# Query stacks a quarter block behind their products, and the first queries inside the last keys block

## The edit

Five things are changed at once.

- In the query phase, half 0's product of block b+3 stands at the end of block b (it stood in the first quarter of block b+1), and half 1's product stands in the first quarter of the block (it stood in the second), on all engines. VectorE's two stacks stand directly behind its maximum in quarters 0 and 1.
- Block 0's queries are made in the last keys block, each half in a bank of its own, and its features alternate between the two PSUM pairs. Block 1's queries stand in the last tile but one, also in two banks, and its first two features behind the last tile.
- VectorE has a body of its own for the last keys block, with the choice of experts in quarter 0, ranks, slots and the first part of the tables in quarter 1, the second part in quarter 2.
- ScalarE's conversions of the expert weights stand in keys blocks 2, 3 and 4 instead of the last.
- The low half of the first layer's weights and the sum of two biases are made by GpSimd in keys blocks 4 to 9, instead of by VectorE behind the keys phase.

```diff
 # TensorE, query phase
                     if i == 0:
                         if pb:
                             sum_up(pb, 1)
                         if nnb:
-                            queries(nnb, 0)
-                    if i == 1:
-                        if pb:
-                            turn_sums(pb, 1)
-                        if nnb:
                             queries(nnb, 1)
+                    if i == 1 and pb:
+                        turn_sums(pb, 1)
...
                         if pb:
                             project(pb)
+                        if nnnb:
+                            queries(nnnb, 0)
 # ScalarE, query phase
-                    if i < NH and nnb:
-                        queries_high(nnb, i)
+                    if i == 0 and nnb:
+                        queries_high(nnb, 1)
+                    if i == 3 and nnnb:
+                        queries_high(nnnb, 0)
 # VectorE, query phase
                     if i == 0:
+                        if nnb:
+                            qstack(nnb, 0)
                         if pb:
                             reciprocals(pb, 0)
                         if ppb:
                             residual(ppb)
-                        if nnb:
-                            qstack(nnb, 0)
...
                     if i == 1:
+                        if nnb:
+                            qstack(nnb, 1)
                         if nb:
                             query_max_high(nb)
                             query_max_low(nb)
                         if pb:
                             reciprocals(pb, 1)
-                        if nnb:
-                            qstack(nnb, 1)
-                        if pb:
                             divide(pb, 1)
 # TensorE, keys phase
+            def first_queries(a):
+                if a == 0:
+                    pe.wait_ge(w_late, 16 * len(late))
+                    pe.wait_ge(xT_all_kept, 1)
+                    pe.wait_ge(kst_ready, NBLK)
+                else:
+                    pe.wait_ge(rank_ready, NBLK)
+                mm(first_ps[a], wq_sb[:, a], xnT_all[:, 0], start=True, stop=True).then_inc(qT_done, 1)
+
+            def first_features(t):
+                pe.wait_ge(qst_ready, NH)
+                if t < 2:
+                    pe.wait_ge(dp_free, 2 + BT * NBLK - 1 + t)
+                else:
+                    pe.wait_ge(qmx_step, t - 1)
+                features(pair[t % 2], stack[:, 0], t).then_inc(qf_done, 1)
...
             kv(end, BT - 2)
+            pe.wait_ge(s_const, 3)
+            first_features(0)
             kv(end, BT - 1)
+            first_features(1)
+            first_features(2)
             turn_kv(NB - 1)
+            first_features(3)
...
 # TensorE, tiles phase
+                if j.n == TILES - 2:
+                    pe.wait_ge(h_ready[1], TILES - 1)
+                    pe.wait_ge(xT_all_kept, NBLK)
+                    queries(block_at(1), 0)
+                    queries(block_at(1), 1)
                 result(j, own)
...
+            query_features(after(z), 0)
+            turned_features(z, 0)
+            query_features(after(z), 1)
+            queries(after(z, 2), 0)
 # VectorE, last keys block
+            def last_body(b):
+
+                for s in range(BT):
+                    key_maximum(b, s)
+                    key_max_high(b, s)
+                    key_max_low(b, s)
+                    if s == 0:
+                        values(b, 1)
+                        for n in range(CHOOSE):
+                            choose(b, n)
+                    if s == 1:
+                        ranks(b)
+                        for n in range(3):
+                            slots(b, n)
+                        steps_per_expert()
+                    if s == 2:
+                        tables()
 # ScalarE, keys phase
-                    if type(b.n) is int and b.n == NBLK - 1 and s == BT - 1:
-                        experts_weights()
+                    if 2 <= b.n <= 4 and s == BT - 1:
+                        experts_weights(b.n - 2)
 # GpSimd, keys phase
+                if 4 <= b.n < 8:
+                    first_layer_low(b.n - 4)
+                if 8 <= b.n < 10:
+                    biases(b.n - 8)
```

More of the change, by code:

```diff
@@ L229, in favor_moe_block @@
         mtq = qb[:, 0:BW // 2].bitcast(F16)
+        first_ps, second_ps = [xk[:, :], vb[:, :]], [qb[:, :], bank[1]]
         bias_ps = totals[0][:, 0:2 * NB * NH].rearrange("p (b a o) -> p b a o", a=NH, o=2)
@@ L515, in batch_take, with experts_weights @@
                 last.then_inc(kv_taken, 1)
[L517 to L522, removed]
+            def experts_weights(part):
+                if part == 0:
+                    act.wait_ge(w_late, 16 * len(late))
+                    nc.scalar.activation(w1_hi[:], w1_sb[:], ACT.Copy, scale=W_SCALE).then_inc(whi_done, 1)
+                elif part == 1:
+                    act.wait_ge(whi_done, 1)
+                    nc.scalar.activation(w1_sb[:], w1_sb[:], ACT.Copy, scale=W_SCALE).then_inc(whi_done, 1)
+                else:
+                    nc.scalar.activation(b1_sb[:], b1_sb[:], ACT.Copy, scale=W_SCALE)
+                    nc.scalar.activation(w2_sb[:], w2_sb[:], ACT.Copy, scale=1 / W_SCALE).then_inc(w_ready, 1)
             def body(b):
@@ L541, in body, with queries_high @@
                         keep_xT_all(nb)
+            def queries_high(b, a):
+                act.wait_ge(qT_done, NH * b.n + a + 1)
+                src = qb[:, :]
+                if type(b.n) is int and b.n < 2:
+                    src = first_ps[a] if b.n == 0 else second_ps[a]
+                nc.scalar.activation(part_hi[:, a], src, ACT.Identity, scale=low_rows[:, 0:1],
+                                     bias=bq_low[:, a:a + 1]).then_inc(qhi_done, 1)
             keep_xT(block_at(0))
@@ L600, in qbody @@
             def qbody(b):
-                pb, nb, nnb = before(b), after(b), after(b, 2)
+                pb, nb, nnb, nnnb = before(b), after(b), after(b, 2), after(b, 3)
                 for i in range(2 * NH):
-                    query_exps(b, i)
+                    if i or not (type(b.n) is int and b.n == 0):
+                        query_exps(b, i)
                     if i == 0 and pb:
                         keep_sums(pb, 1)
-                    if i < NH and nnb:
-                        queries_high(nnb, i)
+                    if i == 0 and nnb:
+                        queries_high(nnb, 1)
+                    if i == 3 and nnnb:
+                        queries_high(nnnb, 0)
                     if i == 2:
@@ L627, in _ @@
             kv_of(0, 0)
+            keep_max(z)
             def tile_high(j):
@@ L653, in _ @@
             over_tiles(act, tile_body, 2, experts_two(ACTIVATION))
-            over_blocks(act, qbody, 2, NQ + 1, NQ)
+            query_exps(z, 0)
+            queries_high(after(z, 2), 0)
+            over_blocks(act, qbody, 3, NQ + 1, NQ)
             end = block_at(NBLK - 1)
@@ L816, in _, with steps_per_expert @@
             ends = rank[:, (NBLK - 1) % PER, BT]
-            def tables():
+            def steps_per_expert():
                 dve.wait_ge(rank_ready, NBLK)
@@ L833, in tables @@
                 add_up(over[:], sums)
+            def tables():
                 ts(steps_of[:], steps_of[:], -float(TR), ALU.mult, float(REGION), ALU.add)
@@ L843, in tables, with qstack @@
                                                op0=ALU.mult, op1=ALU.add).then_inc(tab_ready, 1)
+            def qstack(b, a):
+                dve.wait_ge(qhi_done, NH * b.n + a + 1)
+                src = qb[:, :]
+                if type(b.n) is int and b.n < 2:
+                    src = first_ps[a] if b.n == 0 else second_ps[a]
+                nc.vector.scalar_tensor_tensor(out=stack[:, b.q, a], in0=src, scalar=bq_sb[:, a:a + 1], in1=part_hi[:, a],
+                                               op0=ALU.add, op1=ALU.subtract).then_inc(qst_ready, 1)
+            def last_body(b):
[14 more added lines that the diff above has]
+                        tables()
             def body(b):
                 nb, nnb = after(b), after(b, 2)
+                if not nb:
+                    last_body(b)
+                    return
                 for s in range(BT):
@@ L923, in _, with query_maximum @@
             nc.vector.tensor_tensor(out=scores[:, 0], in0=top_all[:, 1], in1=top_all[:, 0], op=ALU.subtract).then_inc(routed, 1)
[L926 to L931, removed]
+            def query_maximum(b, t):
+                dve.wait_ge(qf_done, BT * b.n + t + 1)
+                if t == 0 and not (type(b.n) is int and b.n == 0):
+                    dve.wait_ge(qmx_ready, b.n)
+                src = pair[t % 2] if type(b.n) is int and b.n == 0 else tm
+                nc.vector.tensor_reduce(out=mx[:, t], in_=src[:, :].rearrange("p (h m) -> p h m", h=H), axis=AX.X,
+                                        op=ALU.max, negate=True).then_inc(qmx_step, 1)
```

(34 more changed lines are left out.)

60 lines of the change are left out of this document (28 added, 32 removed).

## The program it belongs to

```python
xn = _layernorm(x, axis=-1)
x = x + _L0_attn_ref(xn, ...) + _L0_ffn_ref(xn, ...)

# attention, per head (16 heads of 8, 64 features)
q_p = favor_features(q, projection_matrix)
k_p = favor_features(k, projection_matrix)
kv = jnp.einsum('bhnm,bhnv->bhmv', k_p, v)
out = jnp.einsum('bhnm,bhmv->bhnv', q_p, kv)
out = out / (normalizer + EPS)

def favor_features(data, proj):
    dn = data / math.sqrt(hd)
    comb = jnp.einsum('bhnd,md->bhnm', dn, proj) - norm_sq
    comb = comb - jnp.max(comb, axis=-1, keepdims=True)
    return jnp.exp(comb) / math.sqrt(m) + EPS

# experts: top 2 of 8 by a softmax of xn @ Wg
h = relu(xm @ W1 + b1); y = h @ W2 + b2; out = sum(y * scores)
```

## The kernel as it stood

| | |
|---|---|
| median of three runs | 624.5 us |
| the profiled execution | 624.47 us |
| its span | 622.7 us |
| TensorE (PE) busy | 517.0 us, 83% |
| VectorE (DVE) busy | 466.6 us, 75% |
| ScalarE (ACT) busy | 317.5 us, 51% |
| GpSimd (POOL) busy | 271.3 us, 44% |
| granted TensorE clock, 226 to 257 us | 0.57 |
| TensorE busy, 226 to 257 us | 15.69 us of 31 |
| granted TensorE clock, 470 to 540 us | 1.00 |
| TensorE busy, 470 to 540 us | 61.56 us of 70 |

### One profiled run, no edit

One profiled execution on the slowest core, in us unless ns is written; L12 is line 12 of the kernel. 1 busy time (PEld: TensorE's weight loads), 2 busy tenths in 40 slices (PEclk: granted clock), 3 DMA queues, 4 the chain that ended last, 5 costly groups with the idle time before them and its releaser, 6 DMA issues.

```text
span 622.7 us, 14205 instructions
## 1 busy us (share of the span) xinstructions
PE 517.0 (83%) x4784; PEld 299.5 (48%) x4784; DVE 466.6 (75%) x1346; ACT 317.5 (51%) x533; POOL 271.3 (44%) x309
## 2 busy tenths in 40 slices
PE   2888888888888764589999999878888888888894
PEld 1343433443344331269999999623344334333442
DVE  6788988989898785367777777556777777777764
ACT  1355555555565651134444444355566565656662
POOL 1066767667676673000000000174554555555453
PEclk9999999999999985579999999988999999999998
DMA  8411122111221114024555555312222223322232
GB/s 252 123 53 57 62 73 63 56 53 61 73 64 40 40 48 123 0 70 136 152 150 150 147 152 150 111 53 67 73 77 68 68 73 92 92 77 73 73 104 66
DMA packets 79620, 54.72 MB, mean 88 GB/s; under 512 B 8896, under 2 KB 74944, under 8 KB 79296
## 3 DMA queue, kind: packets, MB, share of 16 engines
q1 hardware_dynamic: 69264, 36.04, 20.5%
q0 software_dynamic: 8192, 16.79, 9.2%
q10 hardware_dynamic: 2096, 0.99, 0.6%
HBM read 29.94 MB, written 23.86 MB: 86 GB/s over the span
## 4 chain that ended last, share of the span: by engine, by line
PE 61%; DVE 17%; ACT 10%; issue 6%; POOL 3%; DMA 1%; ACTq 0%; POOLq 0%; DVEq 0%; SPq 0%
PE bank L1405 10%; PE pair L1165 6%; PE pair L1290 5%; PE pair L1155 5%; PE bank L1301 4%; PE bank L1264 4%; PE pair L1178 3%; ACT e_space L499 3%; PE bank L1189 3%; DVE mx L967 3%; PE bank L1136 3%; DVE mx L723 3%; POOL v_space L456 3%; DVE xn L698 2%; PE pair L1386 2%
## 5 line engine op out<-in xcount | busy, mean ns | idle before, releaser
L422 POOL DMA_INDIRECT x_rows<-xn,slot x128 | 127.5, 996 | 37.0 <-issue 37.0
L456 POOL DMA_INDIRECT v_space<-y_rows,slot x128 | 121.4, 948 | 42.9 <-issue 39.2
L967 DVE TENSOR_REDUCE mx<-pair 128x16 f32<-128x1024 f32 x64 | 78.3, 1223 | 35.2 <-PE pair L1155 35.2
L580 ACT ACTIVATE e_space<-pair 128x1024 f32<-128x1024 f32 x64 | 65.5, 1024 | 75.2 <-PE pair L1290 75.1
L723 DVE TENSOR_REDUCE mx<-pair 128x16 f32<-128x1024 f32 x64 | 78.1, 1220 | 24.6 <-PE pair L1165 24.6
L443 POOL COPY slot<-y_slots 128x8 uint32<-128x8 uint32 x16 | 3.0, 188 | 208.2 <-DMA y_rows<-y_tile 161.9
L499 ACT ACTIVATE e_space<-pair 128x1024 f32<-128x1024 f32 x64 | 65.6, 1026 | 31.8 <-PE pair L1178 31.8
L1405 PE MATMUL bank<-w_sb,hid 128*128 x568 | 75.5, 276 | 0.0
L1405 PEld LDWEIGHTS bank<-w_sb,hid 128*128 128x128 f32 x568 | 69.0, 192 | 1.5 <-issue 0.2
L1155 PE MATMUL pair<-feat_hi,stack 64*128 64x256 f16 x256 | 34.3, 288 | 31.6 <-DVE stack L962 25.3
L634 ACT ACTIVATE xt_hi<-pair 128x256 f16<-128x256 f32 x71 | 27.2, 384 | 61.4 <-PE pair L1386 61.4
(11 more groups left out here) (150 smaller groups left out, 1104.5 us busy)
## 6 DMA issues: line engine op xcount, KB each, us to landing
x_tile<-x_rows SPq DMA_DIRECT2D x71, 128.0 KB, 2.2
y_rows<-y_tile SPq DMA_DIRECT2D x71, 128.0 KB, 1.9
xb<-in_x SPq DMA_DIRECT2D x16, 256.0 KB, 3.0
x_back<-in_x SPq DMA_DIRECT2D x16, 256.0 KB, 3.8
out<-res SPq DMA_DIRECT2D x16, 256.0 KB, 2.7
w_sb<-in_w SPq DMA_DIRECT2D x2, 1024.0 KB, 6.5
x_rows<-xn,slot POOLq DMA_INDIRECT x128, 2.2
v_space<-y_rows,slot POOLq DMA_INDIRECT x128
```

Of the source, the lines that this page charges most:

```text
L422: pool.indirect_dma_start(x_rows[:, :], bass.IndirectOffsetOnAxis(ap=slot[:, b.q, r * BT + t:r * BT + t + 1], axis=0), xn[:, b.q, t], None ...
L456: pool.indirect_dma_start(y_got[:, b.k, n], None, y_rows[:, :], bass.IndirectOffsetOnAxis(ap=slot[:, b.q, n:n + 1], axis=0)).then_inc(gath ...
L580: nc.scalar.activation(e_query[:, b.k, i], fm[:, :], ACT.Exp).then_inc(qs_free, 1)
L967: nc.vector.tensor_reduce(out=mx[:, t], in_=tm[:, :].rearrange("p (h m) -> p h m", h=H), axis=AX.X, op=ALU.max, negate=True).then_inc(qmx_ ...
```

## Forecast, written ahead of the run

The prediction saw a serial chain bounding the passage from keys to tiles, and TensorE, apart from one wait, bounding the query phase: 624.5 - 20 + 6 + 2 - 17 = 595.5 us; predicted 595 us, range 585 to 608.

## Measured

Change in run time: -2.6%.

The changed kernel takes 607.2 us (median of four runs, 604.19 to 610.61), the kernel before 624.1 us in the same comparison: a ratio of 0.974, with a 95% interval of 0.968 to 0.980. By this ratio it is 16 us faster (the two medians are 16.9 us apart); 595 us had been forecast.

The account below looks back on a forecast made before the run.

Parts of the forecast that it names:

- the new order of the products and stacks in the query phase: Query phase: second product issued one quarter earlier hides 1.2 us of each 1.7 us wait, 14 x 1.2 = 17 us gained.
- The way to the slower side that it feared: Query phase: one bank held across blocks makes TensorE wait twice per block, 48 us not 23.6, about 634 us; slower: chance 0.02.
- The conversions and GpSimd's subtractions inside earlier keys blocks may cost 2 us: Earlier keys blocks: the weights' conversions on ScalarE and GpSimd's subtractions placed there may add 2 us.
- The passage from the keys to the tiles: Serial chain from keys phase to expert tiles: tiles begin near 246 instead of 266.4 us, 20 us gained.
- VectorE would be free for the query stacks: Last keys block: with the tables ahead of the last key maximum, VectorE is free for the query stacks near 236 us.
- About 6 us were forecast to come back around the tiles' end: Around the tiles' end: block 1's two products, first two features and pacing maxima come back, about +6 us.

## Afterwards

### Why the prediction was right in direction, and where it was off

The kernel was forecast at 595 us and took 607.2 us; the direction was right, and the time lies inside the range (585 to 608), but only by 0.8 us, with single runs from 604.2 to 610.6; the gain of 29 us forecast was 16 us. The terms that were off were all off to the slow side, and that the time is still inside the range owes something to luck.

**What made the kernel faster is the new order of the products and stacks in the query phase.** The prediction counted it second and at 17 us, and it is the main cause. With this order alone, put on the kernel before, the kernel took 610.5 us beside 621.6 us, 11.1 us less (a ratio of 0.982, from 0.977 to 0.988); with the whole change except this order it took 621.7 us beside 621.7 us, nothing less. The period of a block fell from 13.72 to 12.94 us, and TensorE's wait for the second stack from 23.6 to 9.6 us over 14 blocks.

**Its size was put too high.** The prediction took 1.2 us off each block, 17 us in all; 0.78 us came off. It had named as reasons that the product must wait for the first stack and that VectorE's maximum stands in front. The second is what was priced too low: a wait of 0.65 us for the stack stayed, since the high part is ready at 489.75 us while VectorE works at a maximum until 490.66 us, and 0.23 us of idle time appeared in front of the second product. The way to the slower side that it feared, a wait for a stack twice in each block because one bank is held across the block's border, did not come: the product waited for a stack twice in the whole phase, 2.3 us in all. In the two profiled executions the query phase gained 14.0 us, counted from block 1's third feature (399.38 us before, 395.87 us after); 14 x 0.78 = 10.9 of it is the period, and the other 3 us lie in the first blocks, where the clock was granted at 0.91 from 400 to 420 us and at 0.66 from 420 to 425 us in the one before and at 1.00 in the one after. Whether the clock accounts for all of these 3 us isn't shown.

**"The conversions and GpSimd's subtractions inside earlier keys blocks may cost 2 us" is the step that failed.** They cost 8.4 us: the last keys block's first maximum stands at 226.42 us instead of 218.01. With GpSimd's part taken out and given to VectorE behind the keys, the keys blocks were 5.0 us shorter. 4.0 of these lie in the six blocks in which GpSimd had its operations; 1.0 lies in an earlier block, in which the granted clock was 0.57 for 4 us in the changed kernel and 1.00 in the other. That kernel took 602.2 us, but its interval (a ratio of 0.964 to 0.976) overlaps the changed kernel's, so the saving is seen in the trace and not surely in the times. 3.5 us beside the kernel before were left, 3.3 of them in three blocks beside or right behind ScalarE's conversions. These are three conversions of 1.90 us where the kernel before had two, since the scaling of the first layer's weights, which VectorE's subtraction used to contain, is now one of its own. No run had the conversions alone put back. The mechanism of GpSimd's share is not GpSimd's time but VectorE's: an operation of 0.22 us on two operands in on-chip memory (SBUF) lasted 1.89 us in one block and ended with GpSimd's subtraction; over the six blocks it lasted 0.21 to 1.89 us. With every subtraction made twice it lasted 3.00 us in that block, and these blocks took 15.23 us each instead of 14.11. The Trainium skill, page "SBUF — State Buffer", section "Who interferes with whom", says that VectorE's tensor_tensor with both inputs in SBUF contends with the reads of GpSimd; the trace agrees, with 1.89 us in place of 0.22 us. The section "SBUF: two separate sides" of the same page of the Trainium skill says that whoever starts first holds the shared ports for its whole instruction and the other stands still. In another block GpSimd's record starts first, at 98.98 us against 99.37, and VectorE's operation lasts 0.87 us, which agrees; but in the block with 1.89 us VectorE's record starts 0.63 us ahead of GpSimd's and it is again VectorE that waits, so the records of this case do not show the order in which the two took the ports.

**The passage from the keys to the tiles was forecast 20 us shorter and became 17.8 us shorter.** That VectorE would be free for the query stacks about 18 us into the last keys block was nearly right: it was 16.3 us (226.42 to 242.76 us), and the query chain was ready for the tiles at 252 us. What the prediction did not see is who would wait next. The tiles then stood 5.07 us for their first load, which waited for stores of zeros that ScalarE's program issues only behind the last batch's sums, at 249 us, although the tables had been ready at 241.2 us. With these stores issued by SyncE the tiles began 4.2 us sooner after the last keys block's first maximum; that kernel's ratio of 0.973 can't be told from 0.974.

**About 6 us were forecast to come back around the tiles' end, and by the two traces they did**: 1.9 us in the tiles, for block 1's two products, and 4.0 us between the first features behind the tiles (391.83 us) and the one with which the phase used to begin (395.87 us). With block 1's part put back ahead of the tiles the passage grew by 5.5 us and the rest of the kernel shrank by 3.0 us, so by the traces moving that part kept at most 2.5 us (the clock was granted at 0.82 and 0.76 from 400 to 408 us in that kernel and at 1.00 in the changed one), and the times (607.8 us, a ratio of 0.978 beside 0.974, with intervals that overlap) do not show even that surely.

**The sum.** The passage gave 17.8 us; 8.4 went to the keys blocks and 5.9 to the tiles' end, which leaves 3.5; the query phase gave 14.0; together 17.5 us, the difference of the two spans. By the times the other parts of the change are worth about nothing (a ratio of 0.999, from 0.995 to 1.003) without the new order, and the whole change is worth 16 us with it. That leaves some 4 us between the sum of the two parts (11.1 and 0.6) and the whole, which is inside the intervals but may also be real. The clock may carry it: in the kernel without the new order TensorE's clock was granted at 0.50 from 392 to 396 and from 404 to 412 us, and from block 1's third feature on its query phase took 228.8 us against 223.3 before, at the same period of 13.72 us in all but two blocks. Executions at one mean granted clock are also closer together than the medians: at 0.962 the changed kernel's spans 605.6 us, and those of the kernel before 616.5 to 619.6 us. Whether the order also keeps the clock up stays open.

### What to carry to other kernels

Read which engine's record gets longer when work is handed to an idle engine, and price the hand-over by that: GpSimd had 1.3 to 2.3 us idle in front of each standard deviation, and filling 1.2 us of it cost 4.0 us in six blocks, 0.7 us in each. When a long serial stretch is cleared, write down each thing that the next stage waits for with the time at which it could be issued, since the second latest becomes the limit: here stores stood ready to go for 8 us behind unrelated work. And work moved from one serial stretch to another earns only the difference of the two; a wait that recurs in each of 14 blocks, at 0.8 us, earned 10.9 us, and of the 17.8 us that looked won in one place 3.5 us were left.

### What the runs showed of the hardware that was not expected

Where GpSimd made its subtraction twice, two GpSimd operations in a row held VectorE's operation through both: it took 3.00 us instead of 0.22, from 125.45 us to the second's end at 128.36. The records of the two leave no gap (the first ends at 127.26 us, the second starts at 127.21), and VectorE got no turn between them.

The granted clock after the same activity is not always the same. Behind the tiles' end the changed kernel and the one with the doubled subtractions show the same TensorE activity in the same windows; here are the rows of the changed kernel and then of the other (window, length, busy us and instructions of PE, PEld, DVE, ACT, POOL, granted clock, DMA share, GB/s):

```profile
392.00:396.00 4.00, 2.98 (x28) 1.17 (x25) 2.45 (x2) 1.46 (x2) 1.45 (x4) 1.00 0.63 176
396.00:400.00 4.00, 1.96 (x18) 0.81 (x14) 1.88 (x2) 0.64 (x2) 3.08 (x4) 1.00 0.21 53
400.00:404.00 4.00, 2.77 (x32) 0.89 (x28) 3.40 (x5) 1.91 (x3) 3.09 (x4) 1.00 0.24 60
```

```profile
392.00:396.00 4.00, 2.99 (x26) 1.21 (x24) 2.45 (x2) 1.80 (x2) 1.85 (x4) 1.00 0.62 171
396.00:400.00 4.00, 1.96 (x12) 0.66 (x10) 1.88 (x2) 0.69 (x1) 3.08 (x4) 0.92 0.23 59
400.00:404.00 4.00, 3.41 (x22) 0.98 (x20) 3.07 (x5) 1.11 (x2) 3.08 (x5) 0.50 0.20 54
```

TensorE was busy 2.98 and 2.99 us, then 1.96 us of 4 in both, and then one kept 1.00 (2.4 GHz) and the other fell to 0.50 (1.2 GHz) until 412 us. From the last result kept to the end, in which their programs are the same, the two took 213.8 and 219.4 us, so one such fall costs about 5.6 us, which is a third of what this change gained; executions of one kernel differ by that much, and a trace of one execution is compared with another only after looking at the clock.
